# Row numbers in the first table load, another order of splits and compares, five one-hot matrices

### Which function is being tuned?

```python
e = jnp.stack([tbl_0[ids[:, 0]], ..., tbl_39[ids[:, 39]]], axis=1)   # 2048 x 40 x 32
vi, vj = e[:, _I_IDX, :], e[:, _J_IDX, :]                            # all pairs i < j
z = jnp.einsum('bke,kef,bkf->bk', vi, W, vj)                         # 2048 x 780
h = jnp.concatenate([z, dense_ctx], axis=1)
h = jnp.maximum(h @ W_top1 + b_top1, 0.0)
h = jnp.maximum(h @ W_top2 + b_top2, 0.0)
y = h @ W_top3
```

### What was edited?

The row numbers become the first 16 columns of the table array and come with the first half of the first table; their own load and semaphore go. ScalarE makes the middle piece of the first half before the high piece of the second. VectorE does the first subtraction before the first compare, and one compare more ahead. For the second and third chunk, two compares stand between the first subtraction and the second. The ring of one-hot matrices has five places, so VectorE is four steps ahead.

```diff
-ONEHOT_SLOTS = 4
+ONEHOT_SLOTS = 5
+ROW_NUMBERS = 16
...
-        row_number = sb("row_number", [P, max(ROW_BLOCKS)])
...
-            raw = early.enter_context(nc.sbuf_tensor("raw", [P, BLOCKS_BEFORE[HOT], PER, DIM], FP32))
+            numbers_raw = early.enter_context(
+                nc.sbuf_tensor("numbers_raw", [P, ROW_NUMBERS + BLOCKS_BEFORE[HOT] * P], FP32))
+            row_number = numbers_raw[:, 0:ROW_NUMBERS]
+            raw = numbers_raw[:, ROW_NUMBERS:].rearrange("p (k s d) -> p k s d", s=PER, d=DIM)
...
-            for half in range(2):
-                act.dma_start(raw[:, FIRST[half]].rearrange("p k s d -> p (k s d)"),
-                              x["hot"][:, FIRST[half].start * P:FIRST[half].stop * P]).then_inc(first_loaded[half], 16)
-            act.dma_start(row_number[:, :], x["rows"]).then_inc(numbers_loaded, 16)
+
+            middle, last = (ROW_NUMBERS + half.stop * P for half in FIRST)
+            act.dma_start(numbers_raw[:, 0:middle], x["hot"][:, 0:middle]).then_inc(first_loaded[0], 16)
+            act.dma_start(numbers_raw[:, middle:last], x["hot"][:, middle:last]).then_inc(first_loaded[1], 16)
...
             split_hi(FIRST[0], first_loaded[0])
+            split_mid(FIRST[0], 0)
             split_hi(FIRST[1], first_loaded[1])
-            split_mid(FIRST[0], 0)
             split_mid(FIRST[1], 1)
...
-            dve.wait_ge(numbers_loaded, 16)
+            split_rest(FIRST[0], 0)
+            dve.wait_ge(first_loaded[0], 16)
             compare(0)
-            split_rest(FIRST[0], 0)
+            split_lo(FIRST[0], 0)
             compare(1)
-            split_lo(FIRST[0], 0)
+            compare(2)
             split_rest(FIRST[1], 1)
-            compare(2)
+            compare(3)
             split_lo(FIRST[1], 1)
             ahead = ONEHOT_SLOTS - 1
...
-                        if HOT_STEPS[j][0] == 0 and HOT_STEPS[j][1] > 0 and HOT_STEPS[j][2] == 0:
-                            split_rest(blocks_of(HOT_STEPS[j][1]), HOT_STEPS[j][1] + 1)
-                            split_lo(blocks_of(HOT_STEPS[j][1]), HOT_STEPS[j][1] + 1)
+                        tile, chunk, row_block = HOT_STEPS[j]
+                        if tile == 0 and chunk > 0 and row_block == 0:
+                            split_rest(blocks_of(chunk), chunk + 1)
+                        if tile == 0 and chunk > 0 and row_block == 2:
+                            split_lo(blocks_of(chunk), chunk + 1)
                         compare(j)
```

More of the change, by code:

```diff
@@ L194, in constants @@
         pick_dense[d, d // PER, PER * DENSE_SLOT + d % PER] = 1.0
-    rows = (np.arange(P)[:, None] + P * np.arange(max(ROW_BLOCKS))[None, :]).astype(np.float32)
-    return {"ident": np.eye(P, dtype=np.float32), "pick": pick, "pick_dense": pick_dense, "rows": rows}
+    return {"ident": np.eye(P, dtype=np.float32), "pick": pick, "pick_dense": pick_dense}
 def lay_out(inputs):
@@ L225, in lay_out @@
     dense[:DENSE] = np.asarray(inputs["dense_ctx"]).T
+    numbers = (np.arange(P)[:, None] + P * np.arange(ROW_NUMBERS)[None, :]).astype(np.float32)
     out = {"ids": ids, "hot_ids": np.ascontiguousarray(ids[:, list(HOT_FIELDS)].T.astype(np.int16)),
-           "hot": hot.reshape(P, -1), "pairs": w, "dense": dense, "w1": w1,
+           "hot": np.concatenate([numbers, hot.reshape(P, -1)], axis=1), "pairs": w, "dense": dense, "w1": w1,
            "w2": np.ascontiguousarray(np.asarray(inputs["W_top2"]).reshape(-1, P, HID2).transpose(1, 0, 2)),
@@ L288, in dlrm_tower_kernel @@
         ids16_loaded = [[sem(f"ids16_loaded{n}_{c}") for c in range(HOT)] for n in range(2)]
-        numbers_loaded = sem("numbers_loaded")
         pick_loaded = sem("pick_loaded")
@@ L348, in load_ids16, with load_raw @@
                              ).then_inc(ids16_loaded[n % 2][c], 16)
+            def load_raw(c):
+                sp.dma_start(raw[:, blocks_of(c)].rearrange("p k s d -> p (k s d)"),
+                             x["hot"][:, ROW_NUMBERS + BLOCKS_BEFORE[c] * P:ROW_NUMBERS + BLOCKS_BEFORE[c + 1] * P],
+                             ).then_inc(raw_loaded[c], 16)
             def load_w(first, last):
@@ L354, in _ @@
             load_ids16(0, 0)
-            sp.dma_start(raw[:, blocks_of(1)].rearrange("p k s d -> p (k s d)"),
-                         x["hot"][:, BLOCKS_BEFORE[1] * P:BLOCKS_BEFORE[2] * P]).then_inc(raw_loaded[1], 16)
+            load_raw(1)
             load_ids16(0, 1)
-            sp.dma_start(raw[:, blocks_of(2)].rearrange("p k s d -> p (k s d)"),
-                         x["hot"][:, BLOCKS_BEFORE[2] * P:BLOCKS_BEFORE[3] * P]).then_inc(raw_loaded[2], 16)
+            load_raw(2)
             load_ids16(0, 2)
```

### What did one profiled run look like?

How to read it: one execution, slowest core, us unless ns; L and a number is a source line. 1 busy time by engine, 2 the same in 40 slices (tenths; PEclk the granted TensorE clock), 3 DMA queues, 4 the chain that set the end, 5 groups by cost and what they waited for, 6 DMA issues and landing times.

```text
span 679.5 us, 13941 instructions
## 1 busy us (share of the span) xinstructions
PE 652.8 (96%) x6232; PEld 187.1 (28%) x6232; DVE 533.0 (78%) x512; ACT 67.3 (10%) x105; POOL 433.2 (64%) x456
## 2 busy tenths in 40 slices
PE   1699999999999999999999999999999999999998
PEld 0233343222222222222222222222222222222243
DVE  3888998899999987788788787887887878787700
ACT  2200101010000010011011110110011100110101
POOL 5777777777777777777777777777777777000000
PEclk9999999999999999999999999999999999999999
DMA  8964112301010111101101101110110111000000
GB/s 226 293 144 81 29 14 42 126 15 15 14 15 14 15 16 14 15 14 15 15 14 15 15 15 15 14 15 14 15 15 14 15 14 15 1 1 1 1 1 0
DMA packets 24052, 22.72 MB, mean 33 GB/s; under 512 B 8308, under 2 KB 22356, under 8 KB 23832
## 3 DMA queue, kind: packets, MB, share of 16 engines
q0 software_dynamic: 14528, 7.70, 8.3%
q1 hardware_dynamic: 9032, 13.60, 7.0%
q10 hardware_dynamic: 432, 0.53, 0.3%
HBM read 21.78 MB, written 0.01 MB: 32 GB/s over the span
## 4 chain that ended last, share of the span: by engine, by line
PE 86%; DVE 10%; issue 2%; DMA 1%; ACT 1%; DVEq 0%; ACTq 0%
PE z_ps L598 27%; PE t_ps L571 27%; PE aux_ps L619 11%; DVE prod L511 6%; PE aux_ps L548 6%; PE t_ps L576 5%; PE t_ps L631 4%; DVE onehot L497 3%; PE aux_ps L626 3%; PE aux_ps L611 2%; DMA row_number<-const_rows 1%; PE t_ps L635 1%; PE aux_ps L639 1%; PE z_ps L593 1%; ACT piece L419 0%
## 5 line engine op out<-in xcount | busy, mean ns | idle before, releaser
L401 POOL DMA_INDIRECT rows<-in_tbl,ids_all x448 | 429.8, 959 | 141.8 <-issue 135.9
L511 DVE TENSOR_TENSOR prod<-t_ps,et_odd 128x1024 f32<-128x1024 f32 x180 | 208.7, 1201 | 51.7 <-PE t_ps L571 43.5
L511 DVE TENSOR_TENSOR prod<-t_ps,et_even 128x1024 f32<-128x1024 f32 x180 | 206.9, 1200 | 32.4 <-PE t_ps L571 26.3
L598 PE MATMUL z_ps<-prod,pick_sb 128*32 128x512 f32 x1560 | 213.1, 604 | 1.6 <-DVE prod L511 1.1
L571 PE MATMUL t_ps<-et_hot,w 32*128 32x512 f32 x704 | 105.8, 640 | 0.0
L548 PE MATMUL aux_ps<-onehot,piece 128*32 128x512 bf16 x1176 | 77.2, 397 | 22.8 <-DVE piece L487 13.7
L619 PE MATMUL aux_ps<-z,w 128*32 128x512 f32 x576 | 82.5, 592 | 0.0
L497 DVE TENSOR_SCALAR onehot<-ids,row_number 128x2048 bf16<-128x2048 int16 (+1 forms) x104 | 68.3, 719 | 12.8 <-DMA row_number<-const_rows 10.8
L598 PEld LDWEIGHTS z_ps<-prod,pick_sb 128*32 128x32 f32 x1560 | 31.6, 108 | 159.4 <-DVE prod L511 145.3
L511 DVE TENSOR_TENSOR prod<-t_ps,et_hot 128x1024 f32<-128x1024 f32 (+1 forms) x40 | 42.6, 1112 | 11.0 <-PE t_ps L571 5.4
L548 PEld LDWEIGHTS aux_ps<-onehot,piece 128*32 128x32 bf16 x1176 | 31.8, 100 | 68.5 <-DVE piece L487 21.1
(11 more groups left out here) (38 smaller groups left out, 188.6 us busy)
## 6 DMA issues: line engine op xcount, KB each, us to landing
rows<-in_tbl,ids_all POOLq DMA_INDIRECT x448, 2.4
ids<-in_hot_ids SPq DMA_DIRECT2D x12, 512.0 KB, 11.2
w<-in_w SPq DMA_DIRECT2D x1, 1792.0 KB
w<-in_pairs SPq DMA_DIRECT2D x2, 576.0 KB, 11.0
w<-in_pairs SPq DMA_DIRECT2D x2, 448.0 KB, 11.1
raw<-in_hot SPq DMA_DIRECT2D x1, 640.0 KB, 13.9
w<-in_pairs SPq DMA_DIRECT2D x2, 320.0 KB, 12.3
raw<-in_hot ACTq DMA_DIRECT2D x2, 256.0 KB, 5.0
```

Of the source, the lines that this page charges most:

```text
L401: nc.gpsimd.indirect_dma_start(rows[:, q % ROW_SLOTS, b, s * DIM:(s + 1) * DIM], None, x[f"tbl_{field}"], bass.IndirectOffsetOnAxis(ap=ids ...
L511: nc.vector.tensor_tensor(prod[:, g % PROD_SLOTS, 2 * half:2 * half + size, :], ps[:, 0:size, :], et(n, right).unsqueeze(1).to_broadcast([ ...
L598: last = nc.tensor.matmul(z_ps[col * DIM:(col + 1) * DIM, :], pick[:, slot, :], prod[:, g % PROD_SLOTS, u, :], start=(block_ > 0 and g == ...
```

### How fast was the old version?

| what | value |
|---|---|
| time, median of 3 runs (range) | 681.6 us (680.64 to 682.62) |
| the profiled execution: its time, its span | 681.26 us, 679.5 us |
| PE (matmul) busy | 652.8 us, 96% |
| DVE (VectorE) busy | 533.0 us, 78% |
| POOL (GpSimd) busy | 433.2 us, 64% |
| ACT (ScalarE) busy | 67.3 us, 10% |
| chain that ended last | PE 86%, DVE 10%, issue 2%, DMA 1%, ACT 1% |
| in it, the load of the row numbers | 1% |

### Did it help?

The kernel now needs 1.7% less time.

The changed kernel takes 669.8 us (median of 5 runs, 669.4 to 670.9) against 681.7 us for the kernel before, timed beside it: ratio 0.9829, 95% interval 0.9816 to 0.9843. That is 11.9 us less. The forecast was 675.0 us, with 672.0 us as the low end of its range.

The account below looks back on a forecast made before the run. TensorE, nearly always busy after 120 us, was taken to bound the kernel, so only earlier savings count: 6.0 us for start and order plus 0.5 for the fifth matrix, 6.5 us, giving 675.0 us, between 672.0 and 678.2.

Parts of the forecast that it names:

- The bound: After 120 us TensorE is busy 519.35 of 520.00 us; only savings before that move the end, one for one.
- The row numbers: At the start: row numbers hold compare 0; field numbers land at 7 to 8.5, TensorE starts near 9.5: about 4 us.
- Start and order together: With the earlier start and the new order, the third chunk starts at about 27.5 us: 6 us earlier.
- The fifth matrix: Between 42 and 112 us, both engines nearly full and total of compares unchanged: adds perhaps 0.5 us.
- The clock: Danger: late field numbers shrink head start to 1.5 us; longer TensorE pause, slow matmuls could take 3 back: 683 us.

### Why the gain was nearly twice the forecast

The kernel gained 11.9 us where 6.5 were forecast. The main cause is the fifth one-hot matrix: it was put at 0.5 us, and with the ring set back to four matrices and the other edits kept the kernel took 675.5 us instead of 669.8, which is 5.8 us. The other parts of the forecast came out nearly as stated.

**The bound.** The forecast said that only savings before 120 us can move the end. TensorE was busy for 518.5 of the 520 us after that, as before, and the lead at VectorE's last compare (114.39 against 102.93, 11.46 us) is the lead at the end (11.9 us) but for 0.4. Right.

**The row numbers.** The forecast said that they alone hold the first compare, that the field numbers land at 7 to 8.5 us, and that TensorE starts near 9.5: 4 us. The first compare began at 7.31, TensorE at 8.72, 5 us earlier. With the row numbers put into the first table load alone, the first compare also began at 7.31 and the kernel took 677.9 us against 681.9: 4.0 us. The mechanism was right and the size nearly. (In that kernel TensorE started at 10.11; the 8.72 of the changed kernel needs the new order of splits too.)

**Start and order together.** The forecast said 6.0 us for both. The changed kernel with only the fifth matrix taken out took 675.5 us, 6.3 us less than before, of which the new order has the step from 677.9 to 675.5, 2.3 us. The total came out, but in part by luck: the 6.0 us were forecast as the lead at the start of the third chunk, and with four matrices that lead was 5.1 us (28.55 against 33.67). It grew to 6.5 at the first pair transform because the third chunk took 6.66 us at the full granted clock and 8.00 before, which the sum of the forecast didn't contain.

**The fifth matrix.** This is the step that failed. The forecast said: "The fifth matrix adds perhaps 0.5 us between 42 and 112 us, where both engines are nearly full and the total of the compares stays." It is worth 5.8 us on top of the rest (675.5 us with four matrices, 669.8 with five) and 4.1 us when it is the only change to the kernel before (677.8 against 681.9). This is the main cause of the miss and the largest single part of the gain: 4.0 for the row numbers, 2.3 for the order and 5.8 for the matrix make 12.1, from 681.9 to 669.8. These are the steps of one chain of kernels, so their sum had to come out; each step is uncertain by an estimated 1 to 2 us, from the intervals. The stretch that the forecast named shows the failure without that noise. From the first pair transform to the last of the stage, TensorE took 74.54 us with four matrices and 71.18 with five, 3.4 us less; with the matrix as the only change it took 71.60 instead of 74.38, 2.8 us less. The forecast had 0.5. The two executions traced (674.7 and 669.4 us) differ by 5.3 us, and a further 1.8 of these lie ahead of that stretch, where the forecast had put nothing: the first transform began at 35.14 with four matrices and at 33.35 with five. How much of the 1.8 is the clock's isn't settled: with four matrices the second chunk took 7.05 us at the lower granted clock, with five 5.36.

The total of the compares did stay. What I took for "nearly full" was not. The windows view of the kernel before (the stretch, its length, busy us of PE, PEld and DVE, and further engines):

```profile
42.00:112.00 70.00, 67.31 (x1084) 25.41 (x1056) 65.52 (x89) 6.28 (x11) 53.55 (x55) 1.00 0.23 42
```

VectorE, which makes what TensorE waits for, needed 103.6 us for the 95.0 us of work up to its last compare. Two engines that are each over 90% busy in a stretch can still spend the rest waiting for each other in turn, and here a deeper ring gave about half of VectorE's idle time back. With four matrices VectorE idled 8.2 us in its list to the last compare (103.10 - 94.93), with five 4.1 (98.28 - 94.15). These 4.0 us, with 0.8 less busy time and a start 0.3 earlier in that trace, are the 5.2 us by which its last compare came earlier. A better term could have been made from the waits of the kernel before. VectorE waited there four times for a pair transform, 3.6 us in all, and six times for a free place in the ring, 1.7 us. One place more lets it make one compare of 0.67 us more before each transform is wanted, up to 4 x 0.67 = 2.7 us, and the waits for a place can go altogether: 4.4 us as an estimate, where the matrix alone brought 4.1. That nearness is partly luck: in the trace with the matrix alone, 2.2 of the 3.6 us for the transforms and 0.8 of the 1.7 for free places were still there, so 2.3 us of these waits went and not 4.4. Behind the other edits, four matrices left VectorE waiting 1.9 us for free places and 0.7 us for the middle piece, and both waits are gone with five. Whether the matrix is truly worth more there stays open: at a mean granted clock of 0.997 the step from four to five matrices is 4.6 us behind the other edits (674.7 to 670.1 by the medians) and 4.7 in the kernel before (680.9 to the one run of 676.2).

The case agrees with a sentence of the Trainium skill, Perfetto Trace Analysis, section "Optimization Strategy": "the same gap repeating for a stretch of the kernel on the engine that should be saturated" can mean too few buffers. The repeating gap was there. TensorE's products waited for a compare 7 times with four matrices, 2.9 us in total, once with five, 0.6 us, and never with six; its weight loads, which run ahead of the products, waited 35 times (15.5 us), 18 times (6.8 us) and 4 times (1.2 us). The case also shows how such a fix ends: a sixth matrix brought the time only from 669.8 to 669.2 us.

**The clock.** The forecast named it only as a danger, a longer pause that would cost slow matmuls. It went the other way: in the trace of before the granted clock was 0.50 for about 3 us after the pause of 4.15 us ahead of the third chunk, in the trace of after it stayed at 1.00. By filling that pause in the kernel before with 16 products that nothing reads the time fell from 681.9 to 680.6 us, so this can be about 1.3 us (0.5 to 1.8 by the interval). It isn't added to the parts above but contained in them. In four of the five timed runs of the changed kernel the mean granted clock was 0.997, which is one such fall, and they took 669.7 to 670.9 us against 669.4 us in the run without any. Of the kernel before, three of 15 runs had 0.997 and took 680.7 to 681.1 us. At this equal clock the two kernels are 10.8 us apart by the medians (680.9 and 670.1), so an estimated 1 us of the whole gain is the clock's. Where it falls in each timed run is not on record, so the share stays open between about nothing and 1.3 us.

### What carries over to other kernels?

Two engines at 94 and 96% of a stretch are not a proof that it has nothing to give: here one more matrix between them took 2.8 to 3.4 us out of some 74. Take the engine that sets the stretch, subtract its busy time from the length of its list, and ask who it waits for and whether that one waits for it in turn; a ring should hold enough finished work to cover the longest piece of other work that its maker does in between. Here that was 3.0 us, against 2.1 us of finished lookups with four places and 2.8 with five, and a sixth place gave only 0.6 us more. And a small table that the first instruction needs can go into the load that comes first anyway: on its own, 5 KB behind two loads of 256 KB took 9.1 us to land. In the first of these loads it cost that load nothing (its first use at 3.99 us against 4.03), and the kernel gained 4.0 us.

### What did the hardware show that was not expected?

The length of a pause of TensorE alone doesn't say whether the granted clock falls to its 1.2 GHz level behind it. It fell behind pauses of 4.15 us (twice), 2.71, 2.69, 2.55 and 2.96 us (twice), and it did not behind pauses of 2.95 (the changed kernel) and 2.63 us (four matrices), nor behind those of 1.5 to 2.3 us before the second chunk. A pause of 2.95 us and one of 2.96 us before the same chunk, in the kernels with five and with six matrices, led to a chunk of 6.66 and one of 8.34 us. The Trainium skill, TensorE: Matmul & The Clock Gate, section "What's actually happening", says that the count of slow matmuls differs from run to run of one kernel. The timed runs agree, by the mean clock: of 15 executions of the kernel before, 3 had a mean granted clock of 0.997 and took 680.7 to 681.1 us, 12 had 0.995 and took 681.4 to 683.4 us.

A slow chunk needn't be paid in full. With six matrices the fall of the clock made the first transform 1.7 us later than with five (35.05 against 33.35), but at the last one of the stage only 0.3 were left (104.84 against 104.53): VectorE went on making matrices, and TensorE caught up. How much of this the sixth matrix itself did isn't shown. But in the kernel before with its pause filled, too, six timed runs with a mean granted clock of 0.997 took 680.0 to 681.1 us and four with 1.0 took 680.0 to 681.0.

The granted clock of the records is 1.00 from the first matmul on, though in the kernel before the first chunk's 96 matmuls took 8.15 us where the second chunk's 96 took 5.38 us. At its start the weight loads, one for each matmul, came four in 0.43 us, and in the second chunk twelve in 0.66 us, half the time for each. So in the first microseconds the durations are a better guide than that number.
